# Later negations and weight fetches in the first attention, and behind the token reads of a cross attention

## The chip, the cores and the metric

The kernel runs on the 8 cores of one Trainium2 chip. Each core computes 2 of the 16 batch rows with its own copy of all weights; the cores don't talk to each other. The time is that of the slowest core in device microseconds. Before the change it was 416.3 us, the median of 3 runs (416.2 to 416.85).

The engines are named as the profile names them: PE is TensorE, DVE VectorE, ACT ScalarE, POOL GpSimd and SP SyncE.

## What is computed

Two transformer layers, each an attention and a mixture of experts (MoE), each with a residual sum, on 128 tokens of 256 values per batch row:

```python
x = x + _L0_xattn_ref(_layernorm(x), ctx, ctx, gamma)   # 8 heads over channels (a)
x = x + _L0_ffn_ref(_layernorm(x), ...)                 # 16 experts, top 4 (b)
x = x + _L1_xattn_ref(_layernorm(x), ctx, ...)          # self and cross heads, fp8 rounding (x, c)
x = x + _L1_ffn_ref(_layernorm(x), ...)                 # causal attention (d), 8 experts top 2 (e)
```

In `_L1_xattn_ref` the normalised tokens are divided by one of four input scales (for q, qx, k and v), rounded to bfloat16 and to fp8, and multiplied with weights: q and k are normalised again per head, and a second set of heads attends to keys and values made from `ctx`.

## The kernel before

One program with one in-order instruction stream per engine. Its stages run one after the other: attention a (0 to 53 us), MoE b (to 131 us), the tokens of the cross attention (to about 154 us), cross attention c (to 267 us), causal attention d (to 342 us) and MoE e. Work inside a stage is ordered by `ticks` (L112): a list of (lag, function) pairs; in tick t each function runs for step t minus its lag. Every wait on a semaphore stands in its engine's stream, so all that is written behind it waits too.

**Weights.** All weights are read as 60 chunks of 1024 to 1536 columns, numbered through the stages: 0 to 15 for b, 16 to 19 for the keys and values of ctx (x), 20 to 35 for c, 36 to 43 for d, and 44 to 59 for e. A chunk is kept as two bfloat16 parts, and takes three steps:
- `load(n)` (L184): POOL issues a DMA that casts the chunk to bfloat16 (the upper part). It waits until chunk n-16 is used and until n-3 chunks are negated.
- the negation: the upper part times -1 is written to the lower part, by DVE (`negate_on_vector`, L193) for the chunks 0 to 8, by ACT (`negate`, L199) for the rest. It waits for the load to land.
- `lower(n)` (L208): POOL issues a DMA that adds the exact chunk to the negated part. It waits for the negation and for the landing of `lower(n-4)`.

`fetch(n)` (L216) is `lower(n)` and then `load(n+4)`. So four loads and some four lowers are under way at a time. The matmuls of a chunk wait for its lower part. In a, `fetch(n)` stands in every second tick of POOL, from tick 4, and the negation of chunk n in every second tick of DVE, from tick 3; chunk 8 is negated at the end. In step u of MoE b, ACT's stream is `first_part(u-1)` (L579), `gates(u)` (L565), then the negation of chunk u+9; POOL's is `fetch(u+8)`.

**Attention a** (L239): 16 steps (8 heads, 2 batch rows). DVE makes the query and the minimum, ACT the exponentials, POOL scales them (`scale`, L302) and copies the value columns out of `ctxT` (`value`, L295), and PE multiplies and transposes in float32. Ahead of its steps ACT waits for the DMA of `ctxT` and casts it to `ctx2` (L377), and POOL subtracts that (L289), issues `load(0)` and goes on. `ctx2` is first read near the end of MoE b.

**Between b and c.** `ContextHeads` (L823) makes the keys and values of ctx: eight fills of a bank by PE (`fill`, L839), each read by ACT (`evacuate`, L854). `after_moe` (L864) has five of them, with one negation behind each of the first four. `CrossTokens` (L1019) then normalises x (`double_norm`, L895), turns it by PE, reads it from PSUM in eight activations (L1046, the token reads), rounds it in two halves on DVE and writes the upper part of the result on ACT in two halves (L1055). POOL's stream here is `heads.fetch(0)`, the root for the norm (L921), `heads.fetch(1)` to `(3)`, and then the memset of `ca_zeros` (L1215). PE waits for this memset (`consts`) ahead of its matmul with zeros (L1252), and that stands ahead of the projections of c (L1294). `heads.fetch(i)` is `fetch(16+i+8)`.

**In c, d and e** the tables `LOADS`, `LOWERS` and `NEGATES` say in which step which chunk is loaded, lowered and negated.

## Time and profile before

| what | us |
|---|---|
| median of 3 runs | 416.3 |
| the profiled execution | 416.76 |
| its span on core 0, the slowest | 414.9 |
| spans of the 8 cores | 411.7 to 414.9 |
| granted clock, mean of each core | 0.954 to 0.963 of 2.4 GHz |

Busy shares of the span: PE 87%, DVE 68%, ACT 60%, POOL 41%. The profile's page has the span in 40 slices, the costliest groups of instructions, and the chain of work that ended last. A timeline lists instructions of one engine in order of time, with the idle time ahead of each and who ended it. A "<-" reads "made from", and in brackets "released by".

### The profile page before, as it was taken

What the parts mean: (1) busy time and instruction counts of PE and PEld (TensorE: products, weight loads), DVE (VectorE), ACT (ScalarE), POOL (GpSimd) and SP (SyncE); (2) the same over time, 40 slices, a digit from 0 to 9 for tenths busy, and PEclk for the clock granted to TensorE, in tenths of its full rate; (3) what the DMA queues carried; (4) which work ended last, traced back from release to release, by engine and by line L of the source; (5) the groups of instructions that cost most, each with busy time, mean ns of one, the idle gap of its engine ahead of it and who ended that gap; (6) DMA issues with size and microseconds to landing.
All of it is one profiled execution on the core that took longest, in us unless ns stands there. A gap on an engine that the chain in (4) does not pass through costs nothing.

```text
span 414.9 us, 7925 instructions; the slowest of 8 cores (411.7 to 414.9 us)
## 1 busy us (share of the span) xinstructions
PE 359.2 (87%) x2711; PEld 280.1 (67%) x2720; DVE 283.4 (68%) x863; ACT 249.3 (60%) x585; POOL 170.4 (41%) x232
## 2 busy tenths in 40 slices
PE   7699989999999346989999988757899878999996
PEld 3365458888774025888888876425667656888885
DVE  4399588988894086699999999653546636444444
ACT  3555537555555567998779985045777744854321
POOL 4977824223243405565445653344474411420000
PEclk9999999999999958899999999896999998999999
DMA  4999999999999985675343472819999907699000
GB/s 85 121 154 155 162 156 160 158 153 156 156 159 162 158 128 68 76 94 57 32 65 62 65 99 47 126 9 149 156 153 154 146 12 115 93 156 133 2 2 26
DMA packets 20952, 44.81 MB, mean 108 GB/s; under 512 B 4384, under 2 KB 5424, under 8 KB 20912
## 3 DMA queue, kind: packets, MB, share of 16 engines
q0 software_dynamic: 17280, 43.00, 72.2%
q1 hardware_dynamic: 3632, 1.31, 1.6%
q8 instruction: 22, 0.36, 0.3%
q14 instruction: 18, 0.15, 0.1%
HBM read 87.03 MB, written 0.26 MB: 210 GB/s over the span
## 4 chain that ended last, share of the span: by engine, by line
PE 30%; DVE 21%; issue 20%; POOL 12%; DMA 10%; ACT 6%; DVEq 0%; POOLq 0%; ACTq 0%
PE ps L623 12%; PE ps L660 4%; DVE ca_nq L1485 4%; POOL ca_rstd L1228 4%; DMA w_lower<-in_b_w 4%; DMA w_upper<-in_c_w 4%; DVE ca_stats L1459 3%; POOL w_lower L214 3%; PE ps L1352 2%; DMA w_upper<-in_b_w 2%; PE ps L1315 2%; POOL w_upper L191 2%; DVE ca_y L1524 2%; PE ps L1294 2%; PE ps L433 1%
## 5 line engine op out<-in xcount | busy, mean ns | idle before, releaser
L205 ACT ACTIVATE w_lower<-w_upper 128x1536 bf16<-128x1536 bf16 (+2 forms) x51 | 68.8, 1355 | 32.8 <-DMA w_upper<-in_c_w 17.4
L623 PE MATMUL ps<-m_XT,w_upper 128*128 128x256 bf16 x512 | 87.0, 275 | 0.5 <-DVE m_XT L714 0.5
L623 PE MATMUL ps<-m_XT,w_lower 128*128 128x256 bf16 x256 | 70.5, 275 | 0.0
L623 PEld LDWEIGHTS ps<-m_XT,w_upper 128*128 128x128 bf16 x512 | 50.4, 99 | 7.5 <-DVE m_XT L714 1.1
L660 PE MATMUL ps<-w_upper,m_hT 128*128 128x256 bf16 x256 | 43.6, 272 | 2.4 <-DVE x L809 2.1
L1294 PE MATMUL ps<-w_upper,ct_xs 128*128 128x256 bf16 (+1 forms) x256 | 37.1, 261 | 2.3 <-DVE ct_xs L1073 2.3
L660 PE MATMUL ps<-w_lower,m_hT 128*128 128x256 bf16 x128 | 34.9, 272 | 0.0
L788 DVE TENSOR_TENSOR m_hT<-m_hid,m_hT 128x512 bf16<-128x512 f32 x32 | 22.1, 690 | 18.0 <-ACT m_hT L584 17.9
L214 POOL DMA_DIRECT2D w_lower<-in_e_w x16 | 15.2, 949 | 45.0 <-ACT w_lower L205 45.0
L1228 POOL TENSOR_TENSOR ca_rstd<-ca_var,half 128x6 f32<-128x6 f32 x16 | 21.7, 1355 | 22.5 <-DVE ca_var L1477 22.5
L1416 ACT ACTIVATE ca_qk<-ps,cs_hw 128x256 f32<-128x256 f32 (+1 forms) x64 | 27.9, 539 | 4.7 <-PE ps L1307 4.7
L1208 POOL TENSOR_TENSOR ca_prob<-ca_prob,ca_rsum 128x512 f32<-128x512 f32 x16 | 16.8, 1050 | 33.4 <-DVE ca_rsum L1517 33.4
L1294 PE MATMUL ps<-w_lower,ct_xs 128*128 128x256 bf16 (+1 forms) x128 | 30.4, 260 | 0.0
L660 PEld LDWEIGHTS ps<-w_upper,m_hT 128*128 128x128 bf16 x256 | 24.3, 98 | 7.9 <-issue 2.6
L1294 PEld LDWEIGHTS ps<-w_upper,ct_xs 128*128 128x128 bf16 x256 | 24.3, 104 | 6.3 <-DVE ct_xs L1073 1.9
L623 PEld LDWEIGHTS ps<-m_XT,w_lower 128*128 128x128 bf16 x256 | 25.3, 99 | 3.1
L1405 ACT ACTIVATE ca_prob<-ps,ca_nmax 128x128 f32<-128x128 f32 x64 | 22.9, 380 | 7.1 <-DVE ca_nmax L1510 6.7
L783 DVE TENSOR_TENSOR m_hid<-ps,m_sig 128x512 f32<-128x512 f32 x16 | 11.1, 691 | 22.8 <-ACT m_sig L576 22.7
L214 POOL DMA_DIRECT2D w_lower<-in_b_w x16 | 14.6, 914 | 28.2 <-ACT w_lower L205 24.2
L584 ACT ACTIVATE m_hT<-m_hid 128x512 bf16<-128x512 f32 x32 | 19.8, 620 | 8.3 <-DVE m_hid L783 7.0
L576 ACT ACTIVATE m_sig<-ps 128x512 f32<-128x512 f32 x16 | 9.6, 598 | 24.0 <-PE ps L623 23.8
L214 POOL DMA_DIRECT2D w_lower<-in_c_w x16 | 14.3, 896 | 18.3 <-ACT w_lower L205 18.3
(234 smaller groups left out, 963.5 us busy)
## 6 DMA issues: line engine op xcount, KB each, us to landing
w_upper<-in_b_w POOLq DMA_DIRECT2D x16, 384.0 KB, 13.6
w_lower<-in_b_w POOLq DMA_DIRECT2D x16, 384.0 KB, 14.0
w_upper<-in_e_w POOLq DMA_DIRECT2D x16, 384.0 KB, 10.3
w_lower<-in_e_w POOLq DMA_DIRECT2D x16, 384.0 KB, 9.5
w_upper<-in_c_w POOLq DMA_DIRECT2D x16, 320.0 KB, 13.6
w_lower<-in_c_w POOLq DMA_DIRECT2D x16, 320.0 KB, 11.8
w_upper<-in_d_w POOLq DMA_DIRECT2D x4, 384.0 KB, 6.2
w_lower<-in_d_w POOLq DMA_DIRECT2D x4, 384.0 KB, 7.1
```

The lines of the kernel that those rows point to most:

```text
L205: act.activation(self.parts[1][:, s, cols], self.parts[0][:, s, cols], ACT.Copy, scale=-1.0).then_inc(self.negated, 1)
L214: pool.dma_start(self.parts[1][:, s, cols], self.chunks[n], accum_op=ALU.add).then_inc(self.lower_in[r], 16)
L584: act.activation(hT[:, s, 0].rearrange("p f t -> p (f t)"), hid[:, s, :], ACT.Copy).then_inc(h_hi, 1)
L623: mm = pe.matmul(GU[:, 2 * (u % 2) + half, blocks(f)], w.part(a, FIRST + u, at, at + P), XT[:, b, ch, :], start=(ch == 0 and (a, b) == PRO ...
L660: mm = pe.matmul(OUT[:, e % 2 * B + t, 0:D], hT[:, u % 2, b, f, t * P:(t + 1) * P], w.part(a, FIRST + u, at, at + D), start=(part == 0 and ...
L788: dve.tensor_tensor(hT[:, s, 1].rearrange("p f t -> p (f t)"), hid[:, s, :], hT[:, s, 0].rearrange("p f t -> p (f t)"), ALU.subtract).then ...
L1208: eng.tensor_tensor(prob[:, p], prob[:, p], rsum[:, p, :, None].to_broadcast([P, 4, P]), ALU.mult).then_inc(p_ok, 1)
L1228: pool.tensor_tensor(rstd[:, p, :], var[:, p, :], k.half[:, 0:NH], ALU.pow).then_inc(rstd_ok, 1)
L1294: mm = pe.matmul(QKV[:, bank, lo * P:hi * P], tokens(which, xpart, ch, b), weights, start=(ch == 0 and (wpart, xpart) == PRODUCTS[0]), sto ...
L1405: ins = act.activation(prob[:, p, h, :], S[:, h * P:(h + 1) * P], ACT.Exp, bias=nmax[:, p, h:h + 1], scale=-1.0, accum_out=sums[:, p, h:h ...
L1416: ins = act.activation(qk[:, p, a:b, :].rearrange("p h d -> p (h d)"), TQ[:, a // 4, a % 4 * P:(a % 4 + b - a) * P], ACT.Identity, bias=hw ...
L1485: ins = dve.tensor_scalar(nq[:, p, h, :], source(u, h), mv[:, p, h, 0:1], rstd[:, p, h:h + 1], ALU.subtract, ALU.mult)
```

## The change

It moves work on ACT, POOL, DVE and SP; the arithmetic is the same.
- `ctxT` is loaded from ACT's queue as ACT's first instruction. Before, SP's queue issued it as its seventh DMA.
- `BEFORE` is 7 instead of 8: in every step of MoE b, and in `heads.fetch`, each engine handles the chunk one number lower than before. The tables of c are moved by one step to match, and the last loads and negations of c stand where they stood.
- In a, the cast of `ctxT` (ACT) stands in tick 9 and its subtraction (POOL) in tick 10. POOL issues `load(0)` and `load(1)` and only then waits for `ctxT`. `fetch(n)` stands in tick 2n+6 instead of 2n+4 and the negation of chunk n in tick 2n+5 instead of 2n+3; chunk 7 is negated in tick 18 and chunk 8 in MoE b, on ACT. `fetch(6)` stands ahead of the roots of MoE b's norm.
- In `after_moe` the four negations are gone. The first two (chunks 24 and 25) stand between the two halves of ACT's upper parts of the tokens, the other two (26 and 27) behind the second half.

DVE in a, from the query of step 3 (`a_qm`) on; before:

```order
L339 TENSOR_SCALAR a_qm<-x,a_mv,a_rmask 128x256
L344 TENSOR_REDUCE a_nmax<-ps 128x2
L351 RECIPROCAL a_rsum<-a_sums 128x2
L339 TENSOR_SCALAR a_qm<-x,a_mv,a_rmask 128x256
L344 TENSOR_REDUCE a_nmax<-ps 128x2
L351 RECIPROCAL a_rsum<-a_sums 128x2
L196 TENSOR_SCALAR w_lower<-w_upper 128x1536
L339 TENSOR_SCALAR a_qm<-x,a_mv,a_rmask 128x256
```

and now:

```order
L348 TENSOR_SCALAR a_qm<-x,a_mv,a_rmask 128x256
L353 TENSOR_REDUCE a_nmax<-ps 128x2
L360 RECIPROCAL a_rsum<-a_sums 128x2
L348 TENSOR_SCALAR a_qm<-x,a_mv,a_rmask 128x256
L353 TENSOR_REDUCE a_nmax<-ps 128x2
L360 RECIPROCAL a_rsum<-a_sums 128x2
L348 TENSOR_SCALAR a_qm<-x,a_mv,a_rmask 128x256
L353 TENSOR_REDUCE a_nmax<-ps 128x2
L360 RECIPROCAL a_rsum<-a_sums 128x2
L199 TENSOR_SCALAR w_lower<-w_upper 128x1536
L348 TENSOR_SCALAR a_qm<-x,a_mv,a_rmask 128x256
```

The first negation (`w_lower`) stood behind the third reciprocal (`a_rsum`) and stands behind the fifth.

ACT from the end of MoE b to the first reads of c; `x_kv` is the read of a bank of keys and values, `m_gate` the token reads, `ct_xs` the upper parts, `w_lower` a negation, `ca_qs` the first read of a projection. Before:

```order
L857 ACTIVATE x_kv<-ps 128x512
L205 ACTIVATE w_lower<-w_upper 128x1280
L857 ACTIVATE x_kv<-ps 128x512
L205 ACTIVATE w_lower<-w_upper 128x1280
L857 ACTIVATE x_kv<-ps 128x512
L205 ACTIVATE w_lower<-w_upper 128x1280
L857 ACTIVATE x_kv<-ps 128x512
L205 ACTIVATE w_lower<-w_upper 128x1280
L857 ACTIVATE x_kv<-ps 128x512
L1039 UNCONDITIONAL_BRANCH
L1046 ACTIVATE m_gate<-ps,cs_norm 128x256 x8
L857 ACTIVATE x_kv<-ps 128x512 x3
L1055 ACTIVATE ct_xs<-ct_xq,cs_scale 128x256 x8
L1373 UNCONDITIONAL_BRANCH
L1389 ACTIVATE ca_qs<-ps 128x512
```

and now:

```order
L872 ACTIVATE x_kv<-ps 128x512 x5
L1055 UNCONDITIONAL_BRANCH
L1062 ACTIVATE m_gate<-ps,cs_norm 128x256 x8
L872 ACTIVATE x_kv<-ps 128x512 x3
L1074 ACTIVATE ct_xs<-ct_xq,cs_scale 128x256 x4
L208 ACTIVATE w_lower<-w_upper 128x1280 x2
L1074 ACTIVATE ct_xs<-ct_xq,cs_scale 128x256 x4
L208 ACTIVATE w_lower<-w_upper 128x1280 x2
L1394 UNCONDITIONAL_BRANCH
L1410 ACTIVATE ca_qs<-ps 128x512
```

The token reads stood behind four negations and now stand behind none; `ca_qs` has two right ahead of it.

POOL at the same place, from `heads.fetch(0)` on; the pair of the rows `w_lower`, `w_upper` is a fetch. Before:

```order
L923 ISA
L214 DMA w_lower<-in_c_w 128x1280
L191 DMA w_upper<-in_c_w 128x1280
L214 DMA w_lower<-in_c_w 128x1280
L191 DMA w_upper<-in_c_w 128x1280
L214 DMA w_lower<-in_c_w 128x1280
L191 DMA w_upper<-in_c_w 128x1280
L1213 UNCONDITIONAL_BRANCH
L1215 MEMSET ca_zeros 128x512
L214 DMA w_lower<-in_c_w 128x1280
L191 DMA w_upper<-in_c_w 128x1280
```

and now:

```order
L939 ISA
L217 DMA w_lower<-in_c_w 128x1280
L194 DMA w_upper<-in_c_w 128x1280
L217 DMA w_lower<-in_c_w 128x1280
L194 DMA w_upper<-in_c_w 128x1280
L217 DMA w_lower<-in_c_w 128x1280
L194 DMA w_upper<-in_c_w 128x1280
L1234 UNCONDITIONAL_BRANCH
L1236 MEMSET ca_zeros 128x512
L217 DMA w_lower<-in_c_w 128x1280
L194 DMA w_upper<-in_c_w 128x1280
```

The order is the same around `ca_zeros`, but the three fetches ahead of it lower the chunks 24, 25 and 26, where they lowered 25, 26 and 27. The last of them waits for the negation of chunk 26, which on ACT now stands behind the second half of the tokens.

```diff
--- before.py
+++ after.py
@@ -83,11 +83,14 @@
                     for n in names[:2]:
                         sp.dma_start(self.small[n][:], io[n]).then_inc(self.first_in, 16)
                 sp.dma_start(self.ctxn[:, b, :], io["ctx"][:, b, :]).then_inc(self.ctx_in[b], 16)
-            sp.dma_start(self.ctxT[:], io["ctxT"]).then_inc(self.ctxT_in, 16)
             for n in names[2:]:
                 if n == "b_db":
                     sp.wait_ge(self.db_zeroed, 1)
                 sp.dma_start(self.small[n][0:io[n].shape[0]], io[n]).then_inc(self.small_in, 16)
+
+        @self.block.scalar
+        def _(act):
+            act.dma_start(self.ctxT[:], io["ctxT"]).then_inc(self.ctxT_in, 16)
 
         @self.block.gpsimd
         def _(pool):
@@ -142,20 +145,20 @@
     SLOTS = 16
     RING = 4
     LEAD = 4
-    BEFORE = 8
+    BEFORE = 7
 
     LOADS = {
-        "c": {**{u: [32 + u] for u in range(4)}, **{u: [27 + u] for u in range(9, 16)}},
+        "c": {**{u: [31 + u] for u in range(5)}, **{u: [27 + u] for u in range(9, 16)}},
         "d": {-1: [43, 44], 0: [45, 46], 1: [47], 2: [48, 49], 3: [50], 4: [51], 5: [52], 6: [53], 7: [54]},
         "e": {-1: [55, 56], 0: [57], 1: [58], 2: [59]},
     }
     LOWERS = {
-        "c": {**{u: [28 + u] for u in range(8)}, 13: [36], 14: [37], 15: [38]},
+        "c": {**{u: [27 + u] for u in range(9)}, 13: [36], 14: [37], 15: [38]},
         "d": {-1: [39, 40], 0: [41, 42], 1: [43], 2: [44, 45], 3: [46], 4: [47], 5: [48], 6: [49], 7: [50]},
         "e": {-1: [51, 52], **{u: [53 + u] for u in range(7)}},
     }
     NEGATES = {
-        "c": {**{u: [29 + u] for u in range(7)}, 11: [36], 12: [37], 13: [38], 14: [39], 15: [40]},
+        "c": {**{u: [28 + u] for u in range(8)}, 11: [36], 12: [37], 13: [38], 14: [39], 15: [40]},
         "d": {0: [41, 42], 1: [43, 44], 2: [45], 3: [46, 47], 4: [48], 5: [49], 6: [50], 7: [51]},
         "e": {-1: [52], **{u: [53 + u] for u in range(7)}},
     }
@@ -285,12 +288,12 @@
             pool.wait_ge(pchain, b + 1)
             pool.tensor_tensor(rstd[:, b:b + 1], rstd[:, b:b + 1], k.half[:, 0:1], ALU.pow).then_inc(rstd_ok, 1)
         root(0)
-        pool.wait_ge(k.ctx_hi, 1)
-        pool.tensor_tensor(k.ctx2[:, 1], k.ctxT[:], k.ctx2[:, 0], ALU.subtract).then_inc(k.ctx_lo, 1)
         for b in range(B):
             pool.wait_ge(x_in[b], 16)
             pool.wait_ge(ctx_in[b], 16)
         w.load(pool, 0)
+        w.load(pool, 1)
+        pool.wait_ge(k.ctxT_in, 16)
 
         def value(u):
             h, b = u % H, u // H
@@ -305,15 +308,21 @@
             pool.tensor_tensor(prob[:, s], prob[:, s], rsum[:, s, :, None].to_broadcast([P, DC, D]),
                                ALU.mult).then_inc(prob_ok, 1)
 
+        def load(u):
+            if u < 2:
+                w.load(pool, 2 + u)
+
         def fetch(u):
-            if u % 2 == 0:
-                w.fetch(pool, u // 2)
-
-        def load(u):
-            if 1 <= u < w.LEAD:
-                w.load(pool, u)
+            n = u // 2 - 1
+            if u % 2 == 0 and 0 <= n < w.BEFORE - 1:
+                w.fetch(pool, n)
+
+        def ctx_lower(u):
+            if u == STEPS // 2:
+                pool.wait_ge(k.ctx_hi, 1)
+                pool.tensor_tensor(k.ctx2[:, 1], k.ctxT[:], k.ctx2[:, 0], ALU.subtract).then_inc(k.ctx_lo, 1)
         later = lambda u: root(u) if u else None
-        ticks(STEPS, [(0, value), (0, later), (2, scale), (0, load), (4, fetch)])
+        ticks(STEPS, [(0, value), (0, later), (2, scale), (0, load), (4, fetch), (2, ctx_lower)])
 
     @block.vector
     def _(dve):
@@ -365,16 +374,20 @@
                 k.cross.make(dve)
 
         def negate(u):
-            if u % 2 == 0:
-                w.negate_on_vector(dve, u // 2)
+            n = u // 2 - 1
+            if u % 2 == 0 and 0 <= n < w.BEFORE:
+                w.negate_on_vector(dve, n)
+            elif u == STEPS - 1:
+                w.negate_on_vector(dve, w.BEFORE)
         ticks(STEPS, [(-1, measure), (-1, query), (0, minimum), (1, reciprocal), (1, cross_scales), (3, negate),
                       (5, update)])
-        w.negate_on_vector(dve, w.BEFORE)
 
     @block.scalar
     def _(act):
-        act.wait_ge(k.ctxT_in, 16)
-        act.activation(k.ctx2[:, 0], k.ctxT[:], ACT.Copy).then_inc(k.ctx_hi, 1)
+        def ctx_upper(u):
+            if u == STEPS // 2:
+                act.wait_ge(k.ctxT_in, 16)
+                act.activation(k.ctx2[:, 0], k.ctxT[:], ACT.Copy).then_inc(k.ctx_hi, 1)
 
         def exps(u):
             s = u % SLOTS
@@ -392,7 +405,7 @@
                 act.wait_ge(pv_ok, u - 1)
             act.activation(probT[:, u % 2].rearrange("p c q -> p (c q)"), PT[:, u % 2, :],
                            ACT.Copy).then_inc(evac_ok, 1)
-        ticks(STEPS, [(1, exps), (3, evacuate)])
+        ticks(STEPS, [(1, exps), (3, evacuate), (1, ctx_upper)])
 
     @block.tensor
     def _(pe):
@@ -526,6 +539,8 @@
         if rms:
             pool.memset(mv[:], 0.0).then_inc(consts, 1)
             w.planned(pool, tag, -1)
+        else:
+            w.fetch(pool, w.BEFORE - 1)
         for g in range(B):
             pool.wait_ge(var_ok, g + 1)
             pool.tensor_tensor(rstd[:, g:g + 1], var[:, g:g + 1], k.half[:, 0:1], ALU.pow).then_inc(rstd_ok, 1)
@@ -874,8 +889,6 @@
         def _(act):
             for f in range(5):
                 self.evacuate(act, f)
-                if f < self.CHUNKS:
-                    w.negate(act, FIRST + f + w.BEFORE + 1)
 
     def after_norm(self):
 
@@ -886,6 +899,9 @@
 
     def fetch(self, pool, i):
         self.w.fetch(pool, self.FIRST + i + self.w.BEFORE)
+
+    def negate(self, act, i):
+        self.w.negate(act, self.FIRST + i + self.w.BEFORE + 1)
 
 
 
@@ -1050,10 +1066,15 @@
             for f in range(5, heads.FILLS):
                 heads.evacuate(act, f)
             for v in range(KINDS):
+                if v == N:
+                    heads.negate(act, 0)
+                    heads.negate(act, 1)
                 act.wait_ge(rounded, v // N + 1)
                 for c in range(DC):
                     ins = act.activation(self.xs[:, 0, v, c, :], xq[:, v, c, :], ACT.Copy, scale=scale[:, v, c:c + 1])
                 ins.then_inc(xs_hi, 1)
+            heads.negate(act, 2)
+            heads.negate(act, 3)
 
         @block.vector
         def _(dve):
```

## Rows read from the trace of the kernel before

**Rows 1.** The page's 40 slices of 10.4 us: TensorE's clock, DMA share (tenths).
```profile
PEclk9999999999999958899999999896999998999999
DMA  4999999999999985675343472819999907699000
```

**Rows 2.** Timeline at the start, SyncE's queue (columns: start us, us, engine, line, operation).
```profile
3.07 0.43 SPq L85 DMA_DIRECT2D ctxn<-in_ctx  x1
```

**Rows 3.** DMA issues at 3.07 us: operation xcount, size, us from issue to landing.
```profile
ctxn<-in_ctx SPq DMA_DIRECT2D x1, 128.0 KB, 3.4
```

**Rows 4.** Timeline, GpSimd, first attention; in brackets the idle time before, with releaser.
```profile
3.91 0.57 POOL L286 TENSOR_TENSOR a_rstd<-a_rstd,half 128x1 f32<-128x1 f32 x1
8.35 1.16 POOL L289 TENSOR_TENSOR ctx<-ctxT,ctx 128x512 bf16<-128x512 f32 x1 [3.87 <-ACT ctx L377]
9.45 0.80 POOL L191 DMA_DIRECT2D w_upper<-in_b_w  x1
...
12.27 1.03 POOL L305 TENSOR_TENSOR a_prob<-a_prob,a_rsum 128x512 f32<-128x512 f32 x1
```

**Rows 5.** Timeline, VectorE, first attention: the first negation.
```profile
16.66 0.63 DVE L196 TENSOR_SCALAR w_lower<-w_upper 128x1536 bf16<-128x1536 bf16 x1 [4.99 <-DMA w_upper<-in_b_w]
```

**Rows 6.** Stretch: length; busy us of PE, PEld, DVE, ACT, POOL; clock; DMA share; GB/s.
```profile
20.00:50.00 30.00, 28.88 (x142) 17.32 (x140) 25.86 (x49) 17.85 (x56) 24.43 (x37) 1.00 1.06 158
```

**Rows 7.** Timeline, ScalarE, middle and end of the first mixture of experts.
```profile
79.99 0.63 ACT L574 ACTIVATE m_sig<-m_gate 128x512 f32<-128x512 f32 x1
...
120.57 1.27 ACT L205 ACTIVATE w_lower<-w_upper 128x1280 bf16<-128x1280 bf16 x1 [1.49 <-DMA w_upper<-in_c_w]
...
122.27 0.61 ACT L574 ACTIVATE m_sig<-m_gate 128x512 f32<-128x512 f32 x1
124.70 1.27 ACT L205 ACTIVATE w_lower<-w_upper 128x1280 bf16<-128x1280 bf16 x1 [1.82 <-DMA w_upper<-in_c_w]
```

**Rows 8.** Chain that ended last, in the second mixture of experts: start us, us, what.
```profile
357.72 2.62 PE ps L623 x24
360.34 1.31 PE ps L660 x12
```

**Rows 9.** Timeline, VectorE: last addition of the first mixture of experts.
```profile
129.66 0.87 DVE L809 SCALAR_TENSOR_TENSOR x<-ps,b_share,x 128x256 f32<-128x256 f32 x2 [0.68 <-PE ps L660]
```

**Rows 10.** Timeline, ScalarE, between the mixture of experts and the cross attention.
```profile
137.46 1.27 ACT L205 ACTIVATE w_lower<-w_upper 128x1280 bf16<-128x1280 bf16 x1 [2.09 <-DMA w_upper<-in_c_w]
...
143.07 3.75 ACT L1046 ACTIVATE m_gate<-ps,cs_norm 128x256 bf16<-128x256 f32 x8
...
148.09 1.77 ACT L1055 ACTIVATE ct_xs<-ct_xq,cs_scale 128x256 bf16<-128x256 bf16 x4
152.14 1.70 ACT L1055 ACTIVATE ct_xs<-ct_xq,cs_scale 128x256 bf16<-128x256 bf16 x4 [2.28 <-DVE ct_xq L979]
```

**Rows 11.** Timeline, GpSimd, same place: the last fetch ahead of the cross attention.
```profile
139.03 0.86 POOL L214 DMA_DIRECT2D w_lower<-in_c_w  x1 [2.42 <-ACT w_lower L205]
139.59 0.86 POOL L191 DMA_DIRECT2D w_upper<-in_c_w  x1
140.12 0.85 POOL L1215 MEMSET ca_zeros<- 128x512 bf16 x1
```

**Rows 12.** Timeline, TensorE, same place: transposes, the zeroing matmul, first projection, its end.
```profile
133.12 0.77 PE L961 MATMUL ps<-ident,m_norm 128*128 128x128 f32 x4 [0.91 <-DVE m_norm L910]
...
148.42 0.59 PE L1252 MATMUL ps<-ca_zeros 128*128 128x512 bf16 x1 [7.68 <-ACT x_kv L857]
150.13 0.58 PE L1294 MATMUL ps<-w_upper,ct_xs 128*128 128x256 bf16 x2 [1.12 <-DVE ct_xs L1073]
...
155.32 0.31 PE L1294 MATMUL ps<-w_lower,ct_xs 128*128 128x128 bf16 x1
```

**Rows 13.** Stretches: clock while TensorE projects; steady cross attention.
```profile
154.00:156.00 2.00, 1.98 (x15) 1.62 (x16) 1.54 (x6) 0.65 (x3) 0.00 (x0) 0.50 0.25 41
174.00:245.00 71.00, 67.38 (x618) 60.74 (x617) 67.77 (x315) 63.28 (x189) 38.71 (x39) 1.00 0.50 66
```

## The prediction, on record before the changed kernel ran

> **What bounds the kernel now.** I read the 40 slices first. The DMA line is at 9 from the second slice to the fourteenth, so from about 10 to 145 us [rows 1]; between 20 and 50 us its share is 1.06 at 158 GB/s [rows 6]. All of that is the weight stream: loads and lowers in a fixed order. So up to the end of MoE b two things can hold the time: the stream, or the engines.
>
> In MoE b it is the stream, through ACT. ACT's negation of chunk 24 in the last step waits 1.82 us for its load and starts at 124.70; chunk 23's, one step earlier, waited until 120.57 [rows 7]. The last `first_part` stands behind the negation of chunk 24 though it needs nothing of it, and from it follow the last matmuls and the last addition, which ends at 130.53 [rows 9], 5.8 us after chunk 24 landed. How near the engines are: a step costs PE 24 and 12 matmuls, 2.62 + 1.31 = 3.93 us where nothing waits [rows 8]; from the sigmoid of step 5 at 79.99 to that of step 15 at 122.27 it took 4.23 a step [rows 7]. So PE alone would have been 3.0 us faster over these ten steps.
>
> Then I read ACT between the stages. The transposed tokens are ready at 133.12 + 0.77 = 133.89 [rows 12], but the token reads start at 143.07 [rows 10]: ACT is held by negations that wait for loads, the one at 137.46 by 2.09 us [rows 10]. That is 9.2 us in which nothing of the chain advances. Cross attention itself runs at DVE's pace (67.8 of 71.0 us busy) with the DMA at 0.50 [rows 13]; there the weights bind nothing.
>
> In attention a, DVE stands 4.99 us for the first load [rows 5], and POOL's first scaling comes at 12.27, behind the cast of ctxT, its subtraction and two loads [rows 4].
>
> **The change, part by part.**
>
> *Earlier start of the stream.* Load 0 is issued at 9.45; POOL waited 3.87 us for ACT's cast and then subtracted for 1.16 [rows 4]. Now only the tokens' DMAs stand ahead of it; the last of them is issued at 3.07 and lands 3.4 later, at 6.5 [rows 2, 3]. So load 0 goes out at about 6.6, 2.8 us earlier. The later fetches keep their distance: fetch 0 moves by two ticks, but the stall that held the ticks is gone. I take it that the DMA doesn't run dry: four loads of the stream's 2.5 us each (384 KB at 158 GB/s, rows 6) last from about 9 to 19 us, and the first negation would fall into 15 to 17. If it does run dry, all 2.8 can go; that is the lower bound.
>
> *Attention a.* The stall of 4.99 goes (load 0 lands near when the fifth reciprocal is done), and POOL is free some 2 us sooner. Between 3 and 5.5 us of the attention go; cast and subtraction come back in the middle, 1.16 us on POOL, which is busy 24.4 of 30 us there [rows 6], so its gaps hide them; without that cover they cost 1.2. This gain isn't added to the sum: what MoE b needs next is the stream.
>
> *One chunk less ahead of MoE b's end.* The last negation in front of the end is now chunk 23's: 124.70 - 120.57 = 4.1 us [rows 7]. Chunk 8's negation moves from DVE to ACT in step 0, where no load is waited for. With 2.8 that is 6.9. The stream can also have fewer later chunks mixed in when chunk 23 lands, since negations now come behind landings: 0 to 2.3. The cap is PE: attention's gain of up to 5.5, the 3.0 above and the last wait of 1.8 would be 10.3 at most; with 4.5 of attention 9.3. I take 6.9 + 0.9 = **7.8**, with 4.1 and 9.3 as ends.
>
> *Token reads ahead of the negations.* The whole gap between 133.89 and 143.07 closes: **9.2** us. What is late next is only the transposes themselves. The five bank reads that still stand ahead need two fills done before the transposes.
>
> *What is given back.* The last negations have moved to behind the tokens, and POOL is held by them. `heads.fetch(3)` waits for the negation of chunk 26, which on ACT stands behind the second half of the upper parts; behind that fetch on POOL stands the memset of `ca_zeros`, and for that PE waits, with every projection of c. Counted from the token reads, m (before 143.07):
> - first half of upper parts ends at m + 5.0 + 1.8 = m + 6.8 [rows 10];
> - two negations of 1.27 (row at 137.46): m + 9.3. The second half could start at 152.14, m + 9.1, so these two cost 0.2;
> - second half 1.7: m + 11.0; negation 26: m + 12.3;
> - POOL follows a negation by 0.3 (138.73 to 139.03), its memset starts 1.09 later and takes 0.85 [rows 11]: m + 14.5;
> - the zeroing matmul 0.59 [rows 12]: m + 15.1;
> - projection of step 0: 12 matmuls of 256 columns and 12 of 128. At the full clock 1.31 + 0.65 [rows 8]; at the lower level, which 154 to 156 us shows (0.50, [rows 13]), 3.9: m + 19.0.
>
> Before, the same projection ends at 155.32 + 0.31 = m + 12.6 [rows 12]. So **6.4** us are given back. The loads of chunks 24 to 27 have landed by then. If the clock stays at its upper level, the projection takes 1.96 and it is 4.4; if it comes back later than before, 7.5. I take the lower level, because PE stands idle longer than the 7.68 us after which the row at 148.42 shows it there. The Trainium skill, in TensorE: Matmul & The Clock Gate, What's actually happening, says that the array's clock follows how busy it has recently been and falls to 1.2 GHz when idle; by that rule too the term is 6.4 rather than 4.4.
>
> *Behind it.* ACT's negations 28 and on have loads issued 10 us or more ahead. The `LOADS`, `LOWERS` and `NEGATES` of c end in the same steps as before, so the end of c, d and e shift as a block: 0, within 1 us for the clock.
>
> **The sum.** 7.8 + 9.2 - 6.4 = 10.6 us. The profiled execution took 416.76, with 1.86 around its span; 416.76 - 10.6 = 406.2. The median is 0.46 below that execution: **405.7 us**.
>
> **Rivals.**
> - *The stream is as late as before* (dry spells in attention a, now that a fetch comes two ticks later): only 4.1 of MoE b, 4.1 + 9.2 - 6.4 = 6.9, 409.4. For it: fetches come every two ticks of some 2.5 us, and carry 5 us of work, so the DMA has little in hand. Against it: its share never sinks before [rows 6].
> - *The give-back is smaller*: PE's clock holds, or the stream and PE reach the cap: 9.3 + 9.2 - 4.4 = 14.1, 402.2. For it: the fills end later relative to the reads' start than the idle stretch suggests. Against: 10 us of idle PE.
> - *Slower: the clock stays low into cross attention.* PE is busy 67.4 of 71.0 us at the full clock [rows 13], in 12 steps of 6.0; at half the clock a step would be PE's, up to 11.2 us, 5 more. Two more slow steps than before take the whole gain (10.4 of 10.6); three cost 15.6 and give 420.7. Against it: before, the clock was back in about 9 us of projecting, with the same work. The same page of the Trainium skill has dense matmuls bring the clock back, and by that this rival falls too.
> - *The change does nothing for the reads*: the token reads wait for something else, such as the fills' bank reads, and the 9.2 stays. Then MoE's 7.8 less 6.4 is 1.4, 414.9. The order and the idle times of ACT speak against it.
>
> **How the numbers follow.** Forecast 0.65 (403.5 to 408.5), late stream 0.15, smaller give-back 0.14, slow clock 0.03, reads not freed 0.03. The range leaves out the last two, the far end of the late stream, and the far end of the cheap case: 402 to 410.5. A measurement of this kernel tells about 0.2%, 0.8 us, from no change. Faster by more: 0.94; within: 0.02; slower: 0.04.
>
> **What would show it.** Right: load 0 issued near 6.6 and no 5 us wait ahead of the first negation; ACT's waits for loads in MoE b small but for the last steps, last addition near 122.7; the token reads 3.4 us behind it; PE idle about 10 us ahead of its zeroing matmul, which waits for POOL's memset, which waits for ACT's third negation; clock 0.5 behind it; steady c unchanged at 6.0 us a step. Wrong: a DMA share below 0.9 between 20 and 120 us; zeroing matmul released by ACT rather than POOL; a clock at 0.5 for longer than some 10 us in c.

## The result: 411.8 us, 1.1% faster, outside the range

The changed kernel took 411.79 us (median of 4 runs, 411.37 to 412.03) beside 416.25 for the kernel before on the same chip (median of 4, 415.83 to 416.85): a ratio of 0.989, 95% interval 0.9877 to 0.9903. It moved by 4.5 us where 10.6 were forecast; the stated range ended at 410.5. The ratio came out alike in a second group of runs (`a0_again`, 0.9894).

The profiled execution's slowest core is core 3 with 409.5 us. Its slices, which answer to [rows 1]:

```profile
PEclk9999999999999868999999999896999998999999
DMA  5999999999999299874344570839999817899000
```

Up to the thirteenth slice, about 133 us, nothing in them looks starved: the DMA is at 9 from the second slice on. The 2 behind it is new, and is read below.

**The start** (timeline, GpSimd and VectorE, core 3), beside [rows 4, 5]:

```profile
4.82 0.57 POOL L289 TENSOR_TENSOR a_rstd<-a_rstd,half 128x1 f32<-128x1 f32 x1
8.08 1.33 POOL L194 DMA_DIRECT2D w_upper<-in_b_w  x2 [2.69 <-DMA ctxn<-in_ctx]
```
```profile
17.66 0.54 DVE L199 TENSOR_SCALAR w_lower<-w_upper 128x1536 bf16<-128x1536 bf16 x1
```

The wait of 4.99 us in front of the first negation is gone. But load 0 is issued at 8.08, not at 6.6: GpSimd waits 2.69 us for the last of the tokens' reads. Here are the DMA issues around 3.1 us, beside the 3.4 of [rows 3]:

```profile
x<-in_x SPq DMA_DIRECT2D x1, 128.0 KB, 4.5
ctxn<-in_ctx SPq DMA_DIRECT2D x1, 128.0 KB, 4.4
```

The context's 256 KB are now issued by ScalarE at 0.74 us, together with the first of the tokens' reads. That first read shows the price best: it took 2.1 to 2.3 us on the eight cores before and takes 3.0 to 3.9 now. The last read took 3.4 in the mean of the cores and takes 4.2, and load 0 is issued 0.65 us behind its landing. On the mean of the eight cores VectorE's first minimum comes at 8.3 us instead of 6.7, and the attention ends at 50.3 instead of 52.7.

**The stream** (stretch, core 3; beside [rows 6]; then the DMA issues of the same stretch, median us from issue to landing, after and before on core 3):

```profile
20.00:50.00 30.00, 29.01 (x142) 16.91 (x141) 24.22 (x49) 17.90 (x54) 24.34 (x34) 1.00 1.04 142
```
```profile
w_upper<-in_b_w POOLq DMA_DIRECT2D x7, 384.0 KB, 10.6
w_lower<-in_b_w POOLq DMA_DIRECT2D x6, 384.0 KB, 9.1
```
```profile
w_lower<-in_b_w POOLq DMA_DIRECT2D x7, 384.0 KB, 10.7
w_upper<-in_b_w POOLq DMA_DIRECT2D x7, 384.0 KB, 12.0
```

This is what to learn to see: the share hardly moved, from 1.06 to 1.04, but the rate fell to 142 GB/s (before: 160 on this core; in the mean of the eight cores 158 before and 145 now). Transfers were under way for 10.6 and 9.1 us instead of 12.0 and 10.7, and 13 instead of 14 were issued. Fewer are under way at a time, the share still reads as full, and less arrives. The Trainium skill, in Perfetto Trace Analysis, Identifying the Most-Contended Engine, has the DMA judged by the memory's utilization, since the occupancy of 16 engines misleads; by that rule the trace agrees: 142 GB/s stand beside a share of 1.04.

**MoE b** (timeline, ScalarE, then VectorE, core 3; beside [rows 7, 9]):

```profile
118.20 1.27 ACT L208 ACTIVATE w_lower<-w_upper 128x1280 bf16<-128x1280 bf16 x1 [1.49 <-DMA w_upper<-in_c_w]
...
119.89 0.62 ACT L589 ACTIVATE m_sig<-m_gate 128x512 f32<-128x512 f32 x1
121.91 1.27 ACT L208 ACTIVATE w_lower<-w_upper 128x1280 bf16<-128x1280 bf16 x1 [1.40 <-DMA w_upper<-in_c_w]
```
```profile
127.05 0.88 DVE L824 SCALAR_TENSOR_TENSOR x<-ps,b_share,x 128x256 f32<-128x256 f32 x2 [0.86 <-PE ps L675]
```

The last negation ahead of MoE b's end is chunk 23's now, as forecast, but it comes at 121.91, and before it came at 120.57. The last addition ends at 127.93, 2.6 earlier than before (130.53), where 7.8 were forecast. In the mean of the cores it is 127.3 against 129.8.

**Behind MoE b** (timelines of ScalarE, GpSimd and TensorE, core 3, then the clock; beside [rows 10 to 13]):

```profile
131.38 3.77 ACT L1062 ACTIVATE m_gate<-ps,cs_norm 128x256 bf16<-128x256 f32 x8 [1.14 <-PE ps L977]
...
136.44 1.77 ACT L1074 ACTIVATE ct_xs<-ct_xq,cs_scale 128x256 bf16<-128x256 bf16 x4
138.04 2.48 ACT L208 ACTIVATE w_lower<-w_upper 128x1280 bf16<-128x1280 bf16 x2
140.48 1.71 ACT L1074 ACTIVATE ct_xs<-ct_xq,cs_scale 128x256 bf16<-128x256 bf16 x4
142.10 2.41 ACT L208 ACTIVATE w_lower<-w_upper 128x1280 bf16<-128x1280 bf16 x2
148.96 0.60 ACT L1410 ACTIVATE ca_qs<-ps 128x512 f32<-128x512 f32 x1 [4.45 <-PE ps L1315]
```
```profile
139.66 0.90 POOL L217 DMA_DIRECT2D w_lower<-in_c_w  x1 [9.65 <-ACT w_lower L208]
...
143.66 0.86 POOL L217 DMA_DIRECT2D w_lower<-in_c_w  x1 [1.07 <-ACT w_lower L208]
144.22 0.85 POOL L194 DMA_DIRECT2D w_upper<-in_c_w  x1
144.76 0.84 POOL L1236 MEMSET ca_zeros<- 128x512 bf16 x1
```
```profile
130.51 0.77 PE L977 MATMUL ps<-ident,m_norm 128*128 128x128 f32 x4 [0.91 <-DVE m_norm L926]
...
145.70 0.58 PE L1273 MATMUL ps<-ca_zeros 128*128 128x512 bf16 x1 [10.53 <-POOL ca_zeros L1236]
```
```profile
140.00:149.00 9.00, 3.30 (x17) 2.33 (x18) 2.12 (x5) 4.55 (x8) 5.90 (x9) 0.50 0.89 104
149.00:152.00 3.00, 2.98 (x35) 2.67 (x32) 1.94 (x13) 2.52 (x4) 0.21 (x1) 0.88 1.06 155
168.00:239.00 71.00, 66.90 (x616) 60.25 (x615) 67.26 (x312) 64.03 (x189) 39.77 (x41) 1.00 0.53 77
```

The token reads start at 131.38, 0.10 behind the transposes' end (130.51 + 0.77); before, 9.2 lay between. Then TensorE waits 10.53 us for the memset that stands behind the fetches on GpSimd, and these behind the negations on ScalarE. The clock is at 0.50, the lower level (1.2 GHz), from 140 to 149 us and back in the next three (0.88 in the mean). In this wait the loads stop too, which is the slice with the 2. From the token reads to the first evacuation of keys it takes 18.7 us in the mean of the cores, against 12.6.

All-core means, in us, from the timelines: MoE b's end 129.8 to 127.3 (-2.5), from there to the token reads 12.2 to 3.4 (-8.7), from these to the first normed queries 15.7 to 21.8 (+6.1), from there to the end 255.4 to 255.1 (-0.3). The sum, -5.4, is within a rounding of the spans' 413.0 to 407.7.

So two of three terms came as worked out, and one did not. The experiments are about that one, MoE b's end, and then about what was given back.

### The profile page after: what moved, and what is told of

The parts are those of the page before. It is cut to its first block, busy times and chain, and to the rows that moved or that the text cites. A ratio compares the mean times of both kernels' runs of the same rounds, so it can differ in the third digit from the quotient of the medians.

```text
span 409.5 us, 7934 instructions; the slowest of 8 cores (405.8 to 409.5 us)
## 1 busy us (share of the span) xinstructions
PE 358.2 (87%) x2720; PEld 280.8 (69%) x2720; DVE 283.3 (69%) x862; ACT 250.8 (61%) x586; POOL 171.0 (42%) x232
## 4 chain that ended last, share of the span: by engine, by line
PE 33%; issue 22%; DVE 19%; POOL 17%; DMA 4%; ACT 3%; SPq 1%; POOLq 0%; DVEq 0%; ACTq 0%
PE ps L638 13%; PE ps L675 5%; POOL ca_rstd L1249 5%; POOL w_lower L217 4%; DVE ca_nq L1506 4%; POOL w_upper L194 4%; DMA w_lower<-in_b_w 3%; DVE ca_stats L1480 3%; PE ps L1373 3%; PE ps L1336 2%; DVE ca_y L1545 2%; POOL a_prob L308 2%; PE ps L1315 2%; PE ps L446 2%; PE ps L424 2%
## 5 line engine op out<-in xcount | busy, mean ns | idle before, releaser
L208 ACT ACTIVATE w_lower<-w_upper 128x1536 bf16<-128x1536 bf16 (+2 forms) x52 | 70.1, 1360 | 21.2 <-DMA w_upper<-in_x_w 8.0
L638 PEld LDWEIGHTS ps<-m_XT,w_upper 128*128 128x128 bf16 x512 | 50.3, 99 | 7.2 <-DVE m_XT L729 0.9
L1315 PE MATMUL ps<-w_upper,ct_xs 128*128 128x256 bf16 (+1 forms) x256 | 35.3, 254 | 0.0
L1249 POOL TENSOR_TENSOR ca_rstd<-ca_var,half 128x6 f32<-128x6 f32 x16 | 22.0, 1376 | 18.7 <-DVE ca_var L1498 18.7
L1315 PE MATMUL ps<-w_lower,ct_xs 128*128 128x256 bf16 (+1 forms) x128 | 29.3, 253 | 0.0
## 6 DMA issues: line engine op xcount, KB each, us to landing
w_upper<-in_e_w POOLq DMA_DIRECT2D x16, 384.0 KB, 10.4
w_upper<-in_c_w POOLq DMA_DIRECT2D x16, 320.0 KB, 13.5
```

The source lines that it names most:

```text
L208: act.activation(self.parts[1][:, s, cols], self.parts[0][:, s, cols], ACT.Copy, scale=-1.0).then_inc(self.negated, 1)
L638: mm = pe.matmul(GU[:, 2 * (u % 2) + half, blocks(f)], w.part(a, FIRST + u, at, at + P), XT[:, b, ch, :], start=(ch == 0 and (a, b) == PRO ...
L1249: pool.tensor_tensor(rstd[:, p, :], var[:, p, :], k.half[:, 0:NH], ALU.pow).then_inc(rstd_ok, 1)
L1315: mm = pe.matmul(QKV[:, bank, lo * P:hi * P], tokens(which, xpart, ch, b), weights, start=(ch == 0 and (wpart, xpart) == PRODUCTS[0]), sto ...
```

## The experiments

The ratio is always to the kernel before on the same chip in the same group of runs; that kernel took 416.0, 419.1, 414.8 and 415.7 us in the four groups, so microseconds of different groups do not compare. The changed kernel itself was run again only in the last of them (`a0_again`), so that small differences between ratios of different groups are not resolved. "Last addition" is MoE b's, the mean of the eight cores (after: 127.3; before: 129.8). How far that scatters can be read, too: the changed kernel and the four kernels that differ from it only behind MoE b (`a0_again`, `e3_zeros_first`, `e6_warm`, `c9_zeros_warm`) have it between 126.4 and 127.8, and `e4_tokens_only`, which up to there is the kernel before, has it at 130.4. A shift of a microsecond in one profile shows nothing by itself.

### The token part alone

```diff
# on the kernel before: only this part of the change
-                if f < self.CHUNKS:
-                    w.negate(act, FIRST + f + w.BEFORE + 1)
+                if v == N:
+                    heads.negate(act, 0)
+                    heads.negate(act, 1)
...
+            heads.negate(act, 2)
+            heads.negate(act, 3)
```

> The kernel before with the second part of the change alone: the four negations moved from after_moe to behind the token halves, attention a and BEFORE as before. Theory: the parts are separate; the token reads start 9.2 us earlier (133.9 instead of 143.1), 6.0 are given back, and the time is 416.3 - 3.2 = 413.1 (412.5 to 413.7). Rival: with one chunk more still to negate the loads of chunks 26 to 28 are late for ACT's third and fourth negation, 1 to 3 us more are given back, and the time is 414 to 416.

Measured: 413.84 us, ratio 0.9925 (0.9903 to 0.9948), 3.1 us. The token reads come 3.4 behind the last addition and the queries' first norm at +21.8 behind them, as in the changed kernel; the last addition stays at 130.4. So 9.2 less 6.4, 2.8 by the prediction, agrees with the 3.1 (2.2 to 4.0 by the interval), and about 1.4 us of 4.5 are left for the whole of the first part.

### The context's read on its old queue, and the fetches at their old steps

```diff
-        @self.block.scalar
-        def _(act):
-            act.dma_start(self.ctxT[:], io["ctxT"]).then_inc(self.ctxT_in, 16)
+            sp.dma_start(self.ctxT[:], io["ctxT"]).then_inc(self.ctxT_in, 16)
```

> The changed kernel with one edit undone: ctxT is loaded from SP's queue again, as its seventh DMA. Theory Q (ctxT on its own queue takes DMA time from the tokens, so scores and load 0 come late): ctxn of the first batch row lands near 4.4 us instead of 6.7, the first minimum moves from 8.9 to 6.5, load 0 goes out at 6.6 instead of 8.1, chunk 23 lands 1.4 to 2.4 us earlier than 121.9, the time is 409.4 to 410.4. Theory D (the stream loses its time only because the fetches come two ticks later): the start moves but chunk 23 lands within 0.5 us of 121.9, and the time stays at 411.3 to 411.8.

Measured: ratio 0.9929 (0.9904 to 0.9954), first minimum at 7.4 instead of 8.3, load 0 at 7.7 instead of 8.0, but the attention's end at 50.7 and the last addition at 126.7. The first of the tokens' reads is back at 2.1 to 2.4 us on all cores, so the contention is real. But load 0 was expected near 6.6 and comes at 7.7: the context's read accounts for 0.3 us of its delay, and the attention doesn't end earlier for the earlier minimum. That the context loses what the tokens gain would explain this; it is not shown.

```diff
-            n = u // 2 - 1
-            if u % 2 == 0 and 0 <= n < w.BEFORE - 1:
-                w.fetch(pool, n)
+            n = u // 2
+            if u % 2 == 0 and n < w.BEFORE:
+                w.fetch(pool, n)
# and VectorE's negation of chunk n at step 2n likewise
```

> The changed kernel with the fetches of attention a back in tick 2n+4 and the negations in tick 2n+3 (chunk 7's in tick 17, and no fetch ahead of MoE b's roots). Theory D (two ticks later leaves fewer transfers under way, which lowers GB/s from 155 to 143 between 24 and 41 us): 150 GB/s or more there, chunk 23 lands 2 to 3 us earlier than 121.9, the time is 409 to 410. Theory S (the stall of DVE for load 0 comes back and eats it): DVE waits some 1 to 3 us ahead of the first negation, the fetches start as late as now, the time stays within 0.7 us of 411.8.

Measured: ratio 0.9919 (0.9899 to 0.9938), last addition at 128.1. The first fetch comes at 16.0 instead of 18.9, the rate from 20 to 50 us is back at 155 GB/s, but from 50 to 80 us it falls to 133.5, and the attention ends at 52.1. The first negation waits for its load again, 1.75 us on core 0 and 2.79 on core 1. So the late steps are what lowered the rate from 20 to 50 us, and to take them back gains nothing.

### Is it the number of negated chunks?

```diff
         for g in range(B):
             normed(g)
+        if m.clipped:
+            w.negate_on_vector(dve, w.BEFORE + 1)
...
# ScalarE in MoE b: no negation in step 0
```

> The changed kernel, but the ninth chunk (number 8) is negated by VectorE in MoE b's prelude, behind its two normalizations, and ScalarE's steps of MoE b begin with chunk 9. The first attention is as in the changed kernel. It asks whether the stream is starved because the new order leaves only eight negated chunks (0 to 7) until ScalarE's first negation of MoE b at 59.9 us: the fetch of chunk 8 is issued at 61.7, 8.7 behind that of chunk 7. Theory R (the supply of negated chunks holds the stream between 50 and 62 us): the fetch of chunk 8 moves to about 54, the rate between 50 and 80 us rises from 152 to 157 GB/s and more, the negation behind chunk 23's landing comes 1 to 1.5 us earlier (120.9 to about 119.7 in the mean of the cores), and the time is 410.3 to 411.2 (411.8 before). Rival S (the loss lies in the 20 to 50 us, where the rate fell from 158 to 145 GB/s, and the bytes already issued cover 53 to 62): the fetch moves, nothing else does, time 411.8. Rival V (the negation in the prelude, about 1 us of VectorE ahead of the features, delays MoE b's start): 412.5 and more.

Measured: ratio 0.9869 (0.9833 to 0.9906), which the changed kernel's 0.989 lies in; last addition at 128.0, rate from 20 to 80 us 148. The fetch of chunk 8 moves from 61.1 to 54.8 us (core 1), the fetch of chunk 9 then waits until 66.5. No gain: the rate of the changed kernel is 148, too.

> The ninth chunk on VectorE in MoE b's prelude, as in e8_nine, and the first attention's negations and fetches two steps earlier (chunk n's negation at step 2n, its fetch at 2n, as before the change), as in e2_early_fetch. That kernel lost between 50 and 80 us (133.5 GB/s) what it won between 20 and 50 (155). Theory R (a limit on both: the ticks from 20 to 50, the supply of negated chunks from 50 to 62): only both together let the transfers run as before the change, 155 and more in both stretches, although they start earlier; chunk 23's landing comes 2 to 3 us earlier than in the changed kernel (about 118.5 in the mean), the last addition of MoE b at about 125, and the time is 409.3 to 410.3. Rival M (what MoE b's end hangs on is not the stream but its own chain from the attention's end at 50.3): chunk 23 lands earlier but the last addition stays at 127.3 and the time at 411.8. Rival G (a stream that comes earlier is given back behind MoE b): the last addition at 125 and the time at 411.5.

Measured: ratio 0.9847 (0.9812 to 0.9882), last addition at 129.0; the rate in the four stretches of 15 us from 20 to 80 is 151.6, 158.4, 151.1 and 134.9 GB/s (before: 157.8, 158.6, 156.4, 150.5), so the last of them is no better fed than in e2_early_fetch. The ratio leans to a gain, but all four kernels of this group have low ratios, and the profile shows none; theory R, that these two limits explain the loss, is not borne out.

```diff
-    BEFORE = 7
+    BEFORE = 8
# with the steps and tables of the kernel before; early loads and token part stay
```

> The changed kernel with the count of chunks as before the change: VectorE negates nine chunks in and behind the first attention (chunk n at step 2n), GpSimd's fetches stand at step 2n, and the later tables begin with chunk 28 and 32 as before. The early loads, the context's moves and the four late negations behind the token reads stay. Theory F (the stream between 20 and 80 us is fed by ticks and negated chunks, not by the bus: one chunk fewer ahead of MoE b undid the earlier start): with the old feed the rate from 20 to 80 us is 156 GB/s and more again (changed kernel 148), and from the stream's earlier start (first fetch 17.6 to about 16) and the same feed the last addition of MoE b, now behind chunk 24, is 1.5 to 2.5 earlier than in the kernel before with the token part alone (130.4): 128 to 129, time 411.5 to 413. Rival (the start is worth nothing; only the last chunk's number counts): the last addition at 130.4 and the time at 413.8.

Measured: ratio 0.996 (0.9936 to 0.9984), last addition at 129.0, attention's end at 52.8, rate from 20 to 80 us 153 GB/s. The last addition is where theory F had it (128 to 129), but the time is not: no gain over the token part alone (0.9925, 0.9903 to 0.9948, in another group) is to be seen, in which nothing is loaded earlier. It also shows, for the first time, what then turned out to be the answer: on six of the eight cores MoE b's sixteen sigmoids, from the first to the last, took 57.42 us to within 0.05.

### More transfers under way

```diff
-    RING = 4
+    RING = 8
...
-        self.load(pool, n + self.LEAD)
+        if n not in (21, 22):
+            self.load(pool, n + (6 if n < 21 else self.LEAD))
...
-            if u < 2:
+            if u < 4:
                 w.load(pool, 2 + u)
```

> The changed kernel with more transfers under way: the loads of the upper parts run six chunks ahead of the fetches instead of four from the first attention's first steps on until MoE b's last fetches (eight semaphores per direction instead of four); which chunks are negated where and when stays. Theory F (in the changed kernel too few transfers are under way: issue to landing in 20 to 50 us was 10.6 and 9.1 us, before the change 14.1 and 12.8, and the rate fell from 158 to 145 GB/s): the rate from 20 to 80 us rises from 148 to 155 GB/s and more, about 450 KB or 2.9 us of the stream, chunk 23's landing is 2 to 3 us earlier, and MoE b's last addition goes from 127.3 to about 125, the time from 411.8 to 409 to 410. Rival B (the rate is the bus's own in that stretch, whatever is under way, for instance because of the small reads of the context): rate 145 in 20 to 50 as in the changed kernel, time 411.8. Rival W (loads ahead of the lower parts delay these, and so MoE b's chunks): the last addition at 128 to 129, time 413.

Measured: ratio 0.9916 (0.9894 to 0.9938). The feed is cured (stretch and DMA issues of core 3, as above):

```profile
20.00:50.00 30.00, 28.56 (x141) 16.94 (x140) 24.20 (x49) 17.96 (x54) 25.52 (x35) 1.00 1.05 159
82.00:102.00 20.00, 20.00 (x186) 17.92 (x184) 18.57 (x42) 12.00 (x16) 7.43 (x11) 1.00 1.07 159
```
```profile
w_lower<-in_b_w POOLq DMA_DIRECT2D x7, 384.0 KB, 12.1
w_upper<-in_b_w POOLq DMA_DIRECT2D x7, 384.0 KB, 13.1
```

Transfers last 12.1 and 13.1 us again and the rate is 159 GB/s (158 from 20 to 80 in the mean of cores, after: 148). ScalarE no longer waits for any chunk (timeline, ScalarE, core 3):

```profile
62.00 0.63 ACT L590 ACTIVATE m_sig<-m_gate 128x512 f32<-128x512 f32 x1 [0.26 <-DVE m_gate L772]
```
```profile
119.41 0.63 ACT L590 ACTIVATE m_sig<-m_gate 128x512 f32<-128x512 f32 x1 [0.53 <-DVE m_gate L772]
119.95 1.25 ACT L208 ACTIVATE w_lower<-w_upper 128x1280 bf16<-128x1280 bf16 x1
```

The negation of chunk 23 stands without a wait directly behind the last sigmoid, 2.1 us earlier than in the changed kernel in the mean of cores. And still the last addition is at 126.8, within the scatter of the changed kernel's. The attention now ends at 51.7 instead of 50.3, which takes 1.3 us; the rest is in MoE b itself. From sigmoid to sigmoid it is 119.41 - 62.00 = 57.41 us, fifteen steps of 3.83 in the mean, 3.93 each behind the third, and this number is the same on all eight cores. In the row above, from 82 to 102 us, TensorE is busy 20.00 of 20.00 us.

With that number I went back to the kernel before. There, on its core 3:

```profile
61.95 0.63 ACT L574 ACTIVATE m_sig<-m_gate 128x512 f32<-128x512 f32 x1 [0.26 <-DVE m_gate L756]
```
```profile
119.37 0.63 ACT L574 ACTIVATE m_sig<-m_gate 128x512 f32<-128x512 f32 x1
```

57.42 us again, and from 82 to 102 us TensorE is as full there:

```profile
82.00:102.00 20.00, 20.00 (x186) 17.92 (x185) 18.57 (x42) 10.98 (x15) 7.08 (x10) 1.00 1.07 157
```

On that core the stream cost nothing at all; over the eight cores it cost 3.0, 0.0, 2.0, 0.0, 1.1, 2.4, 0.9 and 1.2 us, 1.3 in the mean, and the prediction had read core 0, which has the 3.0. In the changed kernel it costs 2.1.

### Is TensorE the floor?

```diff
-                        for a, b in PRODUCTS:
+                        for a, b in (PRODUCTS[::2] if m.clipped else PRODUCTS):
# on top of the deeper loads; leaves out the weights' upper part times the features' lower part
```

> The kernel with the loads six chunks ahead (e11_deep), and in MoE b's gate and up projection the product of the weights' upper parts with the features' lower part left out: 8 of 24 matmuls of each expert, 0.87 us of TensorE's 3.93 us per expert. (The output is less exact for it.) With six chunks ahead the stream was at 160 GB/s and chunk 23's landing 2.2 us earlier, but MoE b's last addition hardly moved (126.8), and the sixteen gate steps took exactly 57.42 us on all eight cores. Theory T (TensorE's own work is the floor of MoE b; the stream's last chunk was within 1 to 3 us of it, before the change too): with less work for TensorE the gate steps spread by the chunks' landings, shorter than 57.42 in sum, the last addition comes at 122 to 125, 2 to 5 us earlier than in e11_deep, and the time falls with it to 405 to 409 (before the same chip's scale). Rival N (something else, such as the steps of VectorE and ScalarE from gate to gate, sets 3.93 us): the steps stay at 3.93 us, the last addition at 126.8, the time at 411.

This kernel leaves out a product, 8 of 24 matmuls of each expert's first projections, so its time is a measurement of the floor and no gain to be had. Measured: ratio 0.9722 (0.9694 to 0.9749); the last addition at 121.2, 5.6 us earlier than in e11_deep, the sixteen sigmoids in 51.7 us (mean of cores). With less work on TensorE the same stream ends MoE b 5.6 us earlier, so neither the stream nor ScalarE held it: TensorE did. The step went from 3.93 to 3.55 us, less than the 0.87 taken away, since the next floor is close. The row says which one (stretch, core 3, VectorE is the third pair):

```profile
82.00:102.00 20.00, 17.97 (x159) 14.87 (x157) 20.00 (x47) 12.77 (x18) 8.46 (x12) 1.00 1.06 159
```

VectorE is busy 20.00 of 20.00 us.

### The context's subtraction

```diff
-            if u == STEPS // 2:
-                pool.wait_ge(k.ctx_hi, 1)
-                pool.tensor_tensor(k.ctx2[:, 1], ...)
# in MoE b's prelude instead, behind the memory clears; the rounding in the last step
```

> The changed kernel, but the context's two parts are formed as before the change, outside the attention's steps: ScalarE's rounding at its last step, GpSimd's subtraction (1.48 us at 31.1 in the changed kernel, in the middle of the attention) behind the memory clears of MoE b's prelude. The prediction costed that subtraction at nothing. Theory C (it delays the attention: a_qm of VectorE beside it took 3.32 us, and the next minimum waited to 33.80): the attention ends 1 to 1.5 us earlier (50.3 to about 49), and by MoE b's own chain the time is 410.3 to 411.2. Rival (the stream sets MoE b's end, so what the attention gains is lost in a wait for chunks): the attention ends earlier, the last addition of MoE b stays at 127.3, time 411.8.

Measured: ratio 0.9862 (0.983 to 0.9894), attention's end at 50.0 instead of 50.3, last addition at 128.5. The step of 3.32 us that I had noted beside the subtraction was no loss on the whole: for the attention "its gaps hide it" holds within 0.3 us. Theory C's 49 did not come, nor an earlier end of MoE b, whose sigmoids took 60.6 us in this profile (59.5 in the changed kernel); why is not known.

### What was given back: the order of the zeros, and the clock

```diff
         if heads:
+            pool.memset(heads.zeros[:], 0.0).then_inc(heads.zeroed, 1)
             for i in range(1, heads.CHUNKS):
                 heads.fetch(pool, i)
```

> The changed kernel with the memset of ca_zeros ahead of heads.fetch(1), so that PE's projections of c don't wait for ACT's third negation. Theory Z (the 6.0 us given back after the token reads are this wait and the slow clock behind it): PE projects from m + 7.1 (m is the start of the token reads), the k and v part ends near m + 13.5 instead of m + 18.6, limited by ACT's two negations ahead of its first read; the time is 406.5 to 408. Rival N (those negations and the late loads behind them hold c all the same): the time stays above 410.

Measured: 408.71 us, ratio 0.9829 (0.9807 to 0.9851). Keys at m + 13.5 instead of m + 18.7, as expected; the queries' first norm at m + 17.2 instead of m + 21.8, 4.6 earlier, of which 1.5 are lost behind it. The zeroing matmul no longer waits for GpSimd (timeline, TensorE, core 3), and a projection waits for its weights instead, 1.16 us:

```profile
136.05 0.38 PE L1275 MATMUL ps<-ct_zeros 128*128 128x512 bf16 x1 [1.57 <-ACT x_kv L872]
...
144.41 0.58 PE L1317 MATMUL ps<-w_upper,ct_xs 128*128 128x256 bf16 x2 [1.16 <-DMA w_lower<-in_c_w]
```

What holds the start now is ScalarE's own row: it is busy without a gap until the queries' first evacuation, with the four negations among it (timeline, ScalarE, core 3):

```profile
137.32 2.49 ACT L208 ACTIVATE w_lower<-w_upper 128x1280 bf16<-128x1280 bf16 x2
139.76 1.70 ACT L1076 ACTIVATE ct_xs<-ct_xq,cs_scale 128x256 bf16<-128x256 bf16 x4
141.37 2.41 ACT L208 ACTIVATE w_lower<-w_upper 128x1280 bf16<-128x1280 bf16 x2
143.69 0.57 ACT L1412 ACTIVATE ca_qs<-ps 128x512 f32<-128x512 f32 x1
```

```diff
+        if cross:
+            k.keep_clock(pe, 46)
         pe.wait_ge(consts, CONSTS)
```

> The changed kernel with 46 empty matmuls on TensorE ahead of the cross attention's first wait (for the cleared zeros), where it idles 10.5 us in the changed kernel and its granted clock in the records falls to 0.50 from 140 to 149 us. No work of the kernel is changed. Theory K (the clock is a part of the give-back of 6 us: the cross attention's first matmuls at the lower level): behind the zeros the queries and keys come 1 to 2 us faster (first norm of the queries at m+20 instead of m+21.8, counted from the token reads m), and the time is 409.8 to 410.8. Rival H (behind the zeros TensorE waits for others anyway): same time, 411.8. Rival L (the empty matmuls run longer than the wait and delay it): 412.5.

Measured: ratio 0.9861 (0.9848 to 0.9874), the changed kernel's being 0.989 in its own group and 0.9894 in another: about 1.2 us less. From the token reads to the evacuation of the keys it takes 16.7 us instead of 18.7, to the queries' first norm 20.3 instead of 21.8. The empty matmuls take the wait (timeline, TensorE, core 3):

```profile
135.63 10.09 PE L106 MATMUL ps<-still 128*128 128x512 bf16 x46
```

The prediction had put 2.0 on the clock, 6.4 against 4.4, counted to the end of the projection: the keys come 2.0 earlier with the clock at 1.00, and of the 6.1 us given back to the queries' norm 1.5 are the clock's.

### Together

Four kernels tried sums. The first is the changed kernel with zeros first, chunk 8 on VectorE, fetches and negations two steps earlier and the late subtraction.

> The changed kernel with four edits: the cross attention's zeros are cleared ahead of its fetches (alone 3.1 us: 411.8 to 408.7), the ninth chunk is negated by VectorE in MoE b's prelude, the first attention's negations and fetches stand two steps earlier, and the context's subtraction stands in MoE b's prelude. If the edits add up by theory R and theory C: last addition of MoE b at 124.5 in the mean, and the time is 405.5 to 406.8. If only the zeros count: 408.7.

Measured: ratio 0.9814 (0.9782 to 0.9846), the zeros' 0.9829 and nothing visible beyond; last addition at 128.9.

> The changed kernel with the loads six chunks ahead, as in e11_deep, and the zeros of the cross attention cleared ahead of its fetches, as in e3_zeros_first. If the two add up (theory F and the measured 3.1 us of the zeros): 406 to 407.3. If the depth is worth nothing: 408.7. The reach of the first is MoE b's end alone, of the second what lies behind it, so I expect the sum.

Measured: ratio 0.9856 (0.9843 to 0.9869). The last addition is at 127.8, since the attention ends at 52.1, and MoE b is at 57.4 us on all cores. The depth takes the stream off MoE b's path, and with it the attention ends 1.3 to 1.8 us later (51.7 in e11_deep, 52.1 here). Two more loads that GpSimd issues in its first steps are the likely reason; with them moved, in c8_all, it ends at 51.2.

> The changed kernel with the zeros cleared ahead of the fetches (alone 0.9829 of before, against 0.989) and 24 empty matmuls on TensorE spread over the waits of the cross attention's first projections (7 ahead of the zeros, 5, 7 and 5 ahead of its first three runs). In e3_zeros_first the granted clock was 0.50 over these, as in the changed kernel: a pair took 0.63 us instead of 0.38. Theory K (46 empty matmuls in e6_warm gained 1.5 us there): first norm of the queries from m+17.3 to m+16 or 16.5, ratio 0.979 to 0.981. Rival (the waits for the token parts are what is left, the matmuls hide in them): m+17.3, ratio 0.983. Rival L (the empty matmuls delay): m+18, ratio 0.985.

Measured: ratio 0.9849 (0.9821 to 0.9878). The clock is high (0.98 over the span, 0.966 in the changed kernel), but the queries' first norm stays at m + 17.2: with the zeros first it is ScalarE, busy until m + 13.0, that sets the first evacuation, and how fast TensorE projects no longer matters. The rival had the time right and the reason only in part.

> As c9_zeros_warm, and with the loads up to six chunks ahead, the two extra loads now at the attention's steps 3 and 5 where GpSimd has no fetch (in e11_deep at steps 2 and 3: the attention ended 1.4 us later, at 51.7), and the context's subtraction in MoE b's prelude. Theory T and F together: gate steps 57.42 us on all cores, attention's end at 50 to 51, MoE b's last addition at 125.5 to 126.3, ratio 0.975 to 0.979. If the extra loads cost the attention their 1.4 us wherever they stand: 0.981.

Measured: ratio 0.9854 (0.9817 to 0.9891); sigmoids 57.42 us on all cores, last addition at 126.7, attention's end at 51.2. MoE b takes what TensorE's work takes, and nothing of that shows in the time, as something is lost again behind the queries' first norm. From there to the end it takes 257.0 us, in the changed kernel 255.1. The gap opens in the first 24 us of the cross attention. There the stream has become the slower party: from 160 to 175 us the DMA moves 152 GB/s in e3_zeros_first and 151 in c9_zeros_warm, against 130 in the changed kernel. That this is what takes the 1.9 us was not tried by itself and stays open.

None of the four is shown to be better than the plainest, the change with the zeros cleared first, 0.9829 (0.9807 to 0.9851): c4_best's 0.9814 lies within its interval, the others are at 0.9849 to 0.9856.

The yardstick, for the record:

> The changed kernel itself once more, as the yardstick of this group of runs, since the kernel before took 414.8 to 419.1 us on the chips of the other groups. All theories: 0.989 of the kernel before; MoE b's sixteen gate steps take 57.42 us plus 1 to 3 us in which TensorE waits for chunks.

## Why the prediction was wrong

The forecast was 405.7 (402 to 410.5), measured 411.79. Term by term:

- **Token reads, 9.2**: measured 9.1 on the slowest core, 8.7 in the mean. Right, place and size.
- **Given back, 6.4**: measured 6.1 to the evacuation of the keys (m + 18.7, forecast m + 19.0), by the named path: negations on ScalarE, fetches on GpSimd, the memset, TensorE's wait of 10.53 us, the clock at its lower level. Right; e3_zeros_first and e6_warm moved the two parts of it separately.
- **MoE b's end, 7.8**: measured 2.5. This is the step that failed, and three things in it are wrong.
  - *"In MoE b it is the stream, through ACT."* On the slowest core it was, by 3.0 us; in the mean by 1.3. The other 57.42 us from the first sigmoid to the last are TensorE's. The floor under it is the attention's end plus about 9 us of prelude plus 57.42 plus 8.6 behind the last sigmoid, and that floor moves with the attention and the prelude, not with the stream. The cap that the prediction put at 9.3 had the right form, the attention's gain plus TensorE's slack plus the last wait, but 4.5 for the first, 3.0 and 1.8 for the others. Measured in the mean they are 2.4, 1.3 and nothing: from the last sigmoid to the last addition it takes 8.4 us before, and 8.6 in e11_deep, where the last negation doesn't wait. The prelude, from the attention's end to the first sigmoid, which the prediction left out, got 0.7 shorter (9.9 to 9.2). That makes 4.4 at most. e11_deep, in which no chunk is late, got 3.0: 1.0 from the attention, 0.7 and 1.3. The changed kernel got 2.5, as the stream's cost rose from 1.3 to 2.1. With TensorE's work and the attention's end as they were, no arrangement of the stream could have given 7.8.
  - *"So load 0 goes out at about 6.6, 2.8 us earlier."* It came 1.5 earlier (9.5 to 8.0 in the mean). The last of the tokens' reads landed at 7.3 instead of 6.5, and the issue came 0.65 behind that, where the prediction had 0.1. The context's read, put beside the tokens', accounts for 0.3 by e1_sp_queue. The first fetch came 1.3 later (17.6 to 18.9).
  - *"I take it that the DMA doesn't run dry"*: it did, in the form of a lower rate at a full share, and ScalarE's negation of chunk 23 came 1.4 us later than before (119.5 to 120.9 in the mean) instead of 2.8 earlier. The rival "the stream is as late as before" named this, and its sign that would show it, a share below 0.9, was the wrong sign. That rival stood at 409.4 and erred, too, by letting the 4.1 us of one chunk less through: the floor let 2.5 pass.
- **Attention a, 3 to 5.5**: 2.4. The stall of 4.99 went, but the first minimum comes 1.6 later. That this is what took the rest is not shown: in e1_sp_queue the minimum comes 0.9 earlier again and the attention ends no earlier. Why it gained less than 3 stays open. The attention's gain was treated as no part of the sum; it was nearly the whole of it.
- **The subtraction hidden**: right within 0.3 us. **Everything behind, 0**: right, 255.4 to 255.1. **The slow clock into cross attention**: did not happen; from 168 to 239 us it was at 1.00.

Taking the measured terms for the forecast ones gives 2.5 + 8.7 - 6.1 = 5.1 us of span in the mean of the cores; the time, that of the slowest core, moved by 4.5.

## What to carry to other kernels

A wait for a transfer on an engine that is not the floor costs only what it sticks out above the floor. Before you book a gain from an earlier stream, sum the busiest engine's work over the whole stage, on every core and not only the slowest, and ask what sets the moment at which that work can begin: here a stage's end could move by the previous stage's gain and 2.0 us more, 1.3 of them the stream's, whatever the transfers did. Read a stream's supply from its bytes per second and from the time between issue and landing, not from its busy share, and when you move a producer behind a wait, look what small thing stands behind it in its queue: a memset of 0.85 us cost 4.6.

## What the runs showed that I had not expected

- On core 3 a DMA share of 1.04 was seen at 142 and one of 1.06 at 160 GB/s. The two went with 9.1 to 10.6 and 10.7 to 12.0 us from issue to landing; two chunks more under way brought 159 GB/s back.
- With 0.87 us of 3.93 taken from TensorE per expert, the step fell by 0.38 only: VectorE's work per expert is 3.55 us, and there is less than half a microsecond between the two.
- A read of 256 KB put on a second queue at 0.74 us lengthened the 128 KB read that the other queue issued beside it from 2.1 to 2.3 us to 3.0 to 3.9; put back, that read took 2.1 to 2.4. The Trainium skill, in DMA: Bandwidth & Descriptors, Queues, rings and completion order, has each DMA engine take turns between the queues that have work for it; by that rule the two reads share the engines, and the trace agrees: on each of the eight cores the one took 0.8 to 1.8 us longer beside the other.
